# A four-layer gated cross-attention stack on one core: earlier norms at five layer boundaries, reordered ends of the causal layers, and a quantized feed-forward run in units

**Trace summary.** The page is one execution under the profiler, slowest core; times in us unless marked ns, Lnnn a source line. Parts: engine busy times, 40 slices in busy tenths (PEclk is TensorE's granted clock), DMA queues, the critical chain, the costliest instruction groups (busy, mean ns, idle before and its releaser), DMA issues.

```text
span 1783.0 us, 33294 instructions
## 1 busy us (share of the span) xinstructions
PE 1638.3 (92%) x12645; PEld 1352.7 (76%) x12645; DVE 753.5 (42%) x2673; ACT 683.7 (38%) x2168; POOL 240.9 (14%) x376
## 2 busy tenths in 40 slices
PE   7999989889999999998699978889999999999987
PEld 5787877688987777775488966768987777777765
DVE  2534454421026667753011137761124443444466
ACT  2614422322017666644123316643234442444322
POOL 2022100000001111111311123146000000000000
PEclk9999999899999999898599989979999999999988
DMA  9500011349310101300599810226930001000000
GB/s 314 188 1 2 1 39 35 107 152 302 53 45 7 51 2 56 115 1 1 195 330 314 276 38 22 96 76 197 296 129 1 1 1 36 1 1 1 1 1 21
DMA packets 103257, 156.45 MB, mean 88 GB/s; under 512 B 12231, under 2 KB 80959, under 8 KB 102535
## 3 DMA queue, kind: packets, MB, share of 16 engines
q1 hardware_dynamic: 97515, 143.53, 24.8%
q0 software_dynamic: 3552, 9.18, 1.5%
q10 hardware_dynamic: 2048, 1.84, 0.3%
HBM read 147.31 MB, written 11.67 MB: 89 GB/s over the span
## 4 chain that ended last, share of the span: by engine, by line
PE 67%; ACT 7%; DVE 6%; issue 3%; DMA 2%; POOL 1%; SPq 0%; DVEq 0%; ACTq 0%; POOLq 0%
PE psum L539 42%; PE psum L608 5%; PE psum L592 5%; ACT arena L809 4%; PE psum L632 4%; PE psum L886 3%; PE psum L508 2%; DMA moe_b<-in_moe_b 1%; POOL token_rows L1169 1%; PE psum L873 1%; PE psum L1610 1%; PE psum L1611 1%; PE psum L640 1%; ACT arena L532 1%; ACT arena L821 1%
## 5 line engine op out<-in xcount | busy, mean ns | idle before, releaser
L809 ACT ACTIVATE arena<-arena,rowmin 112x375 f32<-112x375 f32 (+1 forms) x584 | 292.9, 509 | 180.3 <-DVE rowmin L726 180.1
L539 PE MATMUL psum<-arena,region 128*128 128x112 f32 (+2 forms) x1920 | 322.8, 326 | 5.4 <-DMA arena<-in_ctxT 1.9
L539 PEld LDWEIGHTS psum<-arena,region 128*128 128x128 f32 x1920 | 261.1, 196 | 66.8 <-issue 3.9
L539 PE MATMUL psum<-region,arena 128*125 128x128 f32 (+5 forms) x1696 | 245.6, 297 | 10.1 <-DVE arena L2193 3.9
L539 PEld LDWEIGHTS psum<-region,arena 128*125 128x125 f32 (+2 forms) x1696 | 208.4, 184 | 46.3 <-issue 21.5
L608 PEld LDWEIGHTS psum<-identity,arena 112*125 112x125 f32 (+1 forms) x1240 | 143.2, 178 | 62.7 <-ACT arena L821 17.2
L608 PE MATMUL psum<-identity,arena 112*125 112x112 f32 (+1 forms) x1240 | 169.6, 280 | 18.2 <-ACT arena L821 5.1
L539 PE MATMUL psum<-arena 128*128 128x128 f32 (+4 forms) x896 | 140.3, 316 | 0.5 <-DMA moe_b<-in_moe_b 0.5
L539 PEld LDWEIGHTS psum<-arena 128*128 128x128 f32 (+2 forms) x896 | 126.1, 192 | 12.1 <-issue 1.6
L592 PE MATMUL psum<-arena 32*112 32x375 f32 (+3 forms) x912 | 134.1, 482 | 0.5 <-DVE arena L704 0.4
L508 PE MATMUL psum<-identity 128*128 128x128 f32 x936 | 118.6, 284 | 16.3 <-DMA token_rows<-arena,token_slots 13.4
(11 more groups left out here) (265 smaller groups left out, 1893.7 us busy)
## 6 DMA issues: line engine op xcount, KB each, us to landing
stream<-in_moe_w SPq DMA_DIRECT2D x36, 1024.0 KB, 7.4
arena<-in_moe_w SPq DMA_DIRECT2D x36, 1024.0 KB, 7.3
arena<-in_ctxT SPq DMA_DIRECT2D x32, 375.0 KB, 4.6
stream<-in_e_wg SPq DMA_DIRECT2D x8, 512.0 KB, 4.3
stream<-in_e_wu SPq DMA_DIRECT2D x8, 512.0 KB, 5.4
stream<-in_e_wd SPq DMA_DIRECT2D x8, 512.0 KB, 6.3
region<-in_e_wg SPq DMA_DIRECT2D x8, 512.0 KB, 7.5
region<-in_e_wu SPq DMA_DIRECT2D x8, 512.0 KB, 8.1
```

Source lines behind the costliest of these rows:

```text
L539: last = pe.matmul(dst, l, r, start=(i == 0), stop=(i == n - 1))
L809: last = act.activation(e, e, ACT.Exp, bias=rowmin[:, j, n:n + 1], scale=-1.0, accum_out=rowsum[:, j, h:h + 1])
```

**Starting point.**

| | us |
|---|---|
| time before (median of 3; 1778.26 to 1780.99) | 1778.86 |
| profiled execution, its own time | 1784.46 |
| profiled execution, span of its records | 1783.0 |
| TensorE multiplications busy (92% of the span, the useless ones counted) | 1638.3 |
| TensorE weight loads busy | 1352.7 |
| VectorE busy (42%) | 753.5 |
| ScalarE busy (38%) | 683.7 |
| GpSimd busy (14%) | 240.9 |

**Reference program.**

```python
def _layernorm(x, axis=-1, eps=1e-05):
    m = jnp.mean(x, axis=axis, keepdims=True)
    v = jnp.var(x, axis=axis, keepdims=True)
    return (x - m) / jnp.sqrt(v + eps)
...
        # _L2_ffn_ref
        for l in range(L):
            x = x + _attn(_ln(x, ln1_w[l], ln1_b[l]), wq[l], wk[l], wv[l], wo[l], bq[l], bk[l], bv[l], bo[l])
            h = _ln(x, ln2_w[l], ln2_b[l])
            moe = _token_moe if l % 2 == 0 else _seq_moe
            x = x + moe(h, gate_w[l], gate_b[l], e_w1[l], e_b1[l], e_w2[l], e_b2[l])
        return x
...
        # _L3_ffn_ref
        def act_quant(x):
            scale = 127.0 / jnp.clip(jnp.max(jnp.abs(x), axis=-1, keepdims=True), EPS, None)
            q = jnp.clip(jnp.round(x * scale), -128.0, 127.0) / scale
            return x + jax.lax.stop_gradient(q - x)
...
        g = bitlinear(x, w_gate)
        u = bitlinear(x, w_up)
        h = jnp.square(jax.nn.relu(g)) * u
        return bitlinear(h, w_down)
...
    x = x + jnp.tanh(g_xattn[2]) * _L2_xattn_ref(_layernorm(x, axis=-1), ...)
    x = x + jnp.tanh(g_ffn[2]) * _L2_ffn_ref(_layernorm(x, axis=-1), ...)
    x = x + jnp.tanh(g_xattn[3]) * _L3_xattn_ref(_layernorm(x, axis=-1), ...)
    x = x + jnp.tanh(g_ffn[3]) * _L3_ffn_ref(_layernorm(x, axis=-1), ...)
```

**Modification.**

1. At five boundaries (l0x to l0f, l0f to l1x, l1x to rt, sh to l2x, l2x to f0) the norm of the next phase's first group stands ahead of the last group's additions in VectorE's program. At l2x to f0 the two norms in a row are applied as one, with a scale that GpSimd computes from the variance.
2. In f0, TensorE's transposes and products that add the chosen experts' second bias (`add_gate_bias`) stand behind the routing products for both groups; in f1, the first group's stand behind the first expert's hidden products. ScalarE's copies move with them.
3. At f0 to f1, the gathered expert outputs have a semaphore for each lane, and additions and statistics go lane by lane.
4. In f1, the mean over rows for the gate comes from products with a column of 1/112 on the normed rows, and no longer from a reduction of the transposed, scaled rows.
5. In l3f, the work goes through in 16 units (group, lane, half) that use three pairs of banks in turn; the first group's norm and quantization stand between steps of the last attention, the second group's between the first group's hidden units, and the rest of the first group's between the second group's units.

The norm of the first group for l0f with its memset, that of the other boundaries, and the rest, cut to its core (`x_norm`, `x_stats`, `norm_rstd` and `add_gated` are unchanged):

```diff
+        hqT = [three(stream[:, j * 4 * T:(j + 1) * 4 * T].bitcast(BF16), 8) for j in range(LANES)]
+        n = 16 * T
+        h_rows = [[w[0:T, :] for w in wide], [stream[0:T, n + j * FF:n + (j + 1) * FF] for j in range(LANES)]]
+        n += LANES * FF
+        x_rows = [[stream[0:T, n + j * 2 * C:n + j * 2 * C + C] for j in range(LANES)], xn]
+        x_steps = [[stream[0:T, n + j * 2 * C + C:n + (j + 1) * 2 * C] for j in range(LANES)], y]
+        assert n + LANES * 2 * C <= 8192
+        assert off["w"] + 1024 + 20 * LANES <= LB
+        tinies = [tiny, three(arena[0:T, off["w"] + 1024:off["w"] + 1024 + 20 * LANES], 20)]
+        gate_bank, up_bank, turn_bank, down_bank = [bank[5], bank[0], bank[2]], [bank[6], bank[1], bank[3]], bank_bf[4], bank[7]
...
+            def rstds_twice(group):
+
+                of, n = slice(group * LANES, (group + 1) * LANES), 3 + 5 * group
+                a, b = tiny[:, 15, :], tiny[:, 18, :]
+                g.wait_ge(s_xrstd, use["f0"] + group + 1)
+                g.tensor_tensor(a, x_rstd[:, of], x_rstd[:, of], ALU.mult).then_inc(s_half, 1)
+                g.wait_ge(s_half, n + 1)
+                g.tensor_tensor(b, a, x_mv[:, :, 1], ALU.mult).then_inc(s_half, 1)
+                g.wait_ge(s_half, n + 2)
+                g.tensor_scalar(a, b, EPS, None, ALU.add).then_inc(s_half, 1)
+                g.wait_ge(s_half, n + 3)
+                g.tensor_tensor(b, a, minus_half[0:T, :], ALU.pow).then_inc(s_half, 1)
+                g.wait_ge(s_half, n + 4)
+                g.tensor_tensor(tiny[:, 16 + group, :], b, x_rstd[:, of], ALU.mult).then_inc(s_half, 1)
+
+            p = p_l2x
+            x_rstds(g, use["l2x"] + 1, 1)
+            attend_gpsimd(g, a2, p, 0)
+            x_rstds(g, use["l2x"] + 2, 0)
+            rstds_twice(0)
+            attend_gpsimd(g, a2, p, 1)
             x_rstds(g, use["f0"] + 1, 1)
+            rstds_twice(1)
...
-                keep_gate_rows(p, l, 0)
                 gate_exp(p, 1)
-                keep_accs(p, 0)
                 if l == 1:
                     for n in range(ITERS * SEQ_ITEMS):
                         seq_gelu(n)
-                        if n == 1:
-                            keep_gate_rows(p, l, 1)
-                            keep_accs(p, 1)
+                        if n < ITERS:
+                            keep_gate_rows(p, l, n)
+                            keep_accs(p, n)
                     continue
                 act.wait_ge(s_rmm, 1)
                 act.copy(count, bank[0][:, 0:T]).then_inc(s_route, 1)
-                keep_gate_rows(p, l, 1)
-                keep_accs(p, 1)
+                for it in range(ITERS):
+                    keep_gate_rows(p, l, it)
+                    keep_accs(p, it)
...
+            def turn_second(it):
+                p = p_f[1]
+                keep_busy(pe, bank_t[3], 14)
+                for j in range(LANES):
+                    pe.wait_ge(*p["normed"].at(0, NORM_A2 + it, j))
+                    for c in range(KC):
+                        last = pe.matmul(bank[7][:, j * KC + c:j * KC + c + 1], xn[j][:, c * P:(c + 1) * P],
+                                         tiny[:, 14, 0:1], start=True, stop=True)
+                last.then_inc(p["hmean_sum"].sem, 1)
+                for j in range(LANES):
+                    for c in range(KC):
+                        last = pe.transpose(turned_second(j, c), xn[j][:, c * P:(c + 1) * P], ident[0:T, 0:T])
+                    last.then_inc(p["turned"].sem, 1)
...
                 if l == 1:
                     items = ITERS * SEQ_ITEMS
+                    pe.wait_ge(*p["g_val"].at(1, 0, LANES - 1))
                     pair_hidden(0)
+                    add_gate_bias(p, l, 0)
...
-                add_gate_bias(p_f[0], 0, 1)
+                for i in range(ITERS):
+                    add_gate_bias(p_f[0], 0, i)
...
+            def gate_up_of(u):
+
+                it, j, h = u // UNITS, u % UNITS // 2, u % 2
+                if h == 0:
+                    pe.wait_ge(*p["xq_ready"].at(it, 0, j))
+                if u >= 3:
+                    pe.wait_ge(*p["h_part"].at(0, 0, u - 3))
+                elif u:
+                    pe.wait_ge(*p_l3x["x_added"].at(ITERS - 1, 0, 2 * u - 1))
+                for dst, w in ((gate_bank[u % 3], w_tg), (up_bank[u % 3], w_tu)):
+                    last = matmuls(pe, dst[0:T, :], [(xqT[j][:, c, :], w[:, c, h * 512:(h + 1) * 512])
+                                                     for c in range(KC)])
+                last.then_inc(p["g_u_out"].sem, 1)
+
+            def turn_hidden(it, j):
+                if j:
+                    pe.wait_ge(*p["q2T_ready"].at(it, 0, j - 1))
+                else:
+                    pe.wait_ge(*(p["q2T_ready"].at(0, 0, LANES - 1) if it else p["xq_ready"].at(1, 0, LANES - 1)))
+                pe.wait_ge(*p["quantized"].at(0, 2 + it, j))
+                for c in range(8):
+                    last = pe.transpose(turn_bank[:, c * T:(c + 1) * T], hq[j][:, c * P:(c + 1) * P],
+                                        ident_bf[0:T, 0:T])
+                last.then_inc(p["q2_turned"].sem, 1)
+
+            def down_of(it, j):
+                if it or j:
+                    pe.wait_ge(*p["x_added"].at(it, 0, j - 1))
+                pe.wait_ge(*p["q2T_ready"].at(it, 0, j))
+                matmuls(pe, down_bank[0:T, 0:C], [(hqT[j][:, c, :], w_td[:, c, :]) for c in range(8)])\
+                    .then_inc(p["proj_out"].sem, 1)
+
             pe.wait_ge(s_tern, 9)
-            for it in range(ITERS):
-                p = p_l3f
-                pe.wait_ge(*end["l3x"])
-                keep_busy(pe, bank_s[3], 20)
-                for j in range(LANES):
-                    pe.wait_ge(*p["q_ready"].at(it, 0, j))
-                    for c in range(KC):
-                        last = pe.transpose(bank_bf[4 + j][:, c * T:(c + 1) * T],
-                                            qx[j][:, c * P:(c + 1) * P], ident_bf[0:T, 0:T])
-                    last.then_inc(p["turned"].sem, 1)
-                for h in range(2):
-                    for j in range(LANES):
-                        if h == 0:
-                            pe.wait_ge(*p["xq_ready"].at(it, 0, j))
-                        else:
-                            pe.wait_ge(*p["h_part"].at(it, 0, j))
-                        for dst, w in ((bank_s[j], w_tg), (bank_t[j], w_tu)):
-                            last = matmuls(pe, dst[0:T, :], [(xqT[j][:, c, :], w[:, c, h * 512:(h + 1) * 512])
-                                                             for c in range(KC)])
-                        last.then_inc(p["g_u_out"].sem, 1)
-                pe.wait_ge(*p["g_relu"].at(it, 1, LANES - 1))
-                keep_busy(pe, bank_s[3], 28)
-                for j in range(LANES):
-                    pe.wait_ge(*p["q_ready"].at(it, 1, j))
-                    for c in range(8):
-                        last = pe.transpose(bank_bf[j][:, c * T:(c + 1) * T], hq[j][:, c * P:(c + 1) * P],
-                                            ident_bf[0:T, 0:T])
-                    last.then_inc(p["q2_turned"].sem, 1)
-                for j in range(LANES):
-                    pe.wait_ge(*p["q2T_ready"].at(it, 0, j))
-                    matmuls(pe, bank_t[j][0:T, 0:C], [(hqT[j][:, c, :], w_td[:, c, :]) for c in range(8)])\
-                        .then_inc(p["proj_out"].sem, 1)
+            for u in range(UNITS):
+                gate_up_of(u)
+            pe.wait_ge(*p["xq_ready"].at(0, 0, LANES - 1))
+            keep_busy(pe, bank[4], 20)
+            turn_quantized(1)
+            for u in range(UNITS, UNITS + 3):
+                gate_up_of(u)
+            turn_hidden(0, 0)
+            gate_up_of(UNITS + 3)
+            gate_up_of(UNITS + 4)
+            down_of(0, 0)
+            turn_hidden(0, 1)
+            gate_up_of(UNITS + 5)
+            gate_up_of(UNITS + 6)
+            down_of(0, 1)
+            turn_hidden(0, 2)
+            gate_up_of(UNITS + 7)
+            down_of(0, 2)
+            turn_hidden(0, 3)
+            down_of(0, 3)
+            pe.wait_ge(*p["h_part"].at(0, 0, UNITS + 5))
+            keep_busy(pe, bank[0], 20)
+            for j in range(LANES):
+                turn_hidden(1, j)
+                if j:
+                    down_of(1, j - 1)
+            down_of(1, LANES - 1)
...
+                if it == ITERS - 1:
+                    v.memset(lanes[:, :, off["e"]:off["e"] + 4 * T].rearrange("p j (i t) -> p j i t", t=T)[:, :, :, 0:1], 0.0)\
+                        .then_inc(s_set, LANES)
+                    v.wait_ge(*p["residual"].at(it, 0, LANES - 1))
+                    x_norm(v, "l0f", p_l0f, 0, lambda j: xn[j])
...
+                if it == ITERS - 1:
+                    x_norm(v, "l1x", p_l1x, 0, lambda j: xn[j])
                 for j in range(LANES):
                     v.wait_ge(*p["proj_out"].at(it, 0, j))
                     v.wait_ge(*p["sig"].at(it, 0, j))
```

(160 more changed lines are left out.)

353 lines of the change are left out of this document (187 added, 166 removed).

**Outcome.** New time over old: 0.9696, so faster.

| | before | after |
|---|---|---|
| time, median (lowest to highest), us | 1778.86 (1778.26 to 1780.99) | 1725.08 (1724.32 to 1726.26) |
| ratio, 95% interval | | 0.9696 (0.9679 to 0.9713) |
| profiled execution: span, us | 1783.0 | 1723.4 |
| granted clock, mean of the span | 0.948 | 0.961 |
| VectorE busy, us | 753.5 | 741.0 |

The change takes 53.8 us off the median, 3.0%. The two profiled executions lie 59.6 us apart, since the one of before took 1784.46 us, 5.6 us above its median.

The account below looks back on a forecast made before the run. TensorE was taken to bound the middle of every phase, so only phase ends, where it idles or turns useless products, could gain. The terms summed to 54.5 us, less 5 us held back: 1729 us, range 1714 to 1745 us.

Parts of the forecast that it names:

- the quantized feed-forward: Last stage, l3f: overlapping units make VectorE the limit at 46 us; stage 55 us for 77.5 us, 22 us less.
- The bias products of the first causal layer: f0: without them ahead, routing, scatter and expert loads come 8 us earlier; they fit into the wait for scattered rows.
- Four boundaries, 8 us: Boundaries other than into the first causal layer: one norm of four lanes, 1.4 us, and some start-up leave the path.
- The boundary into the causal layers, 6.5 us: l2x to f0: first transposes start about 6.5 us after the last addition; the merged, earlier norm gives 6.5 us.
- The exit of the second causal layer: f1: 2 us from starting sequence experts before bias products, and 4 us from the mean by products over two groups.
- the order of the bias products: f1: starting the sequence experts before the bias products gives 2 us.
- the mean by products: f1: saves most of a wait of 2.8 us in each of two groups, 4 us.
- Tokens lane by lane, 4 us: f0 to f1: adding tokens lane by lane hides most of 3.25 us of additions and a set of statistics.
- 5 us held back: Taken off the summed gain for last-attention stalls by inserted VectorE work and a lower clock where useless products go.

**Why the prediction was right, and where it was not.**

The forecast was 1729 us with a range of 1714 to 1745 us; the kernel took 1725.08 us, after 1778.86 us before. The sum came out near, 3.9 us too small a gain, but four of its parts were wrong by more than that or nearly as much, in both directions. Their errors cancelled, so the nearness of the total is partly luck. The terms are measured in one trace of each kernel, and these two traces lie 59.6 us apart where the medians lie 53.8 us apart.

**The main cause.** The kernel became faster because it stopped standing still at the ends of its phases, and the largest such place was the quantized feed-forward: with it alone put back the kernel took 1745.48 us, 20.4 us more. The forecast was 22 us, as a stage of 55 us in place of 77.5 us, bound by VectorE. The stage took 56.5 us, and VectorE was busy for 47.0 us of it (forecast 46; 5.9 us of its work went under the attention instead of 8 us, and some 4 us were saved instead of 3 us). Most of this is overlap: with only the first group's norm and quantization moved back behind the last additions the kernel took 1729.59 us, 4.5 us more, so some 16 us belong to the units, by subtraction.

**The bias products of the first causal layer.** The forecast was that taking them off the way to the routing gives 8 us and that they fit into the wait for the scattered rows. The rows came 9.0 us earlier, and with the order alone put back they came 6.6 us later after the projection ahead of them, and the kernel took 1729.3 us. The products fitted into the wait: behind them TensorE was idle for 9.8 us more, until the scattered rows came. That step held.

**Four boundaries, 8 us: the step that failed.** The prediction took it that the norm's 1.4 us and some start-up leave the path at each. The norm did leave it, but the four gave 1.7 us in all in this trace, and 2.9 to 4.3 us in the traces of five kernels with the same code there. At two of them (into the first feed-forward and into the third attention) this trace lost 1.3 and 1.7 us; over all six traces the first lay between 1.3 us lost and 0.3 us gained, and the second lost 0.5 to 1.7 us. There the end of the norm was not the last thing waited for: behind the earlier transpositions stand waits of 4.1 us for VectorE's mixing (0.7 us before) and of 2.5 us for the context's transfer (1.5 us before). The change had also taken useless products away, and with the longer rest TensorE's granted clock was 0.83 in the stretch of the first feed-forward, so that 48 products, which started 2.4 us earlier than before, took 10.3 us in place of 7.2 us (8.7 to 9.9 us in the other five traces). With 48 useless product instructions put into these two rests the products took 7.2 us again, the first boundary gave back 3.0 us and the second 1.8 us against this trace, and the kernel took 1721.96 us. At the boundary into the routing only 1.0 us was left: the second group's transpositions now wait 3.0 us for their norm, where they waited 2.2 us. For the two places with the longer rests, this agrees with what the Trainium skill says in "TensorE: Matmul & The Clock Gate", under "What's actually happening": "the default state is throttled, and activity releases the throttle."

**The boundary into the causal layers, 6.5 us: too small.** It gave 11.2 us. The transpositions start 6.8 us earlier after the projection, as forecast. The rest goes with the clock again, this time in the kernel's favour: between 700 and 764 us the granted clock was 0.87 before, and between 700 and 750.5 us it was 0.97 after. That the clock is the cause here was read from the traces and not tried by itself.

**The exit of the second causal layer: too small, and for another reason.** The forecast was 2 us for the order of the bias products and 4 us for the mean by products (over two groups). The order gave nothing (31.7 us for the exit with the old one, 32.8 us with the new one). The exit and the expert products behind it gave 9.6 us, and 8.7 us of them come from a part of the change that the prediction did not count: in the step that adds the bias, two identity products of 512 columns stand ahead of the gate products, in place of four of 256 that alternate with them. With that alone put back the kernel took 1730.41 us. The mean by products was not tried by itself. In the first group the way from its projection to the next group's got 0.1 to 1.7 us shorter (seven traces), and in the second group everything but the bias step gave 1.6 us (42.0 us from the projection to the long row of expert products, against 43.6 us before). So the mean and the order together gave some 2 to 3 us in place of 6 us. The Trainium skill gives 128x512 as the largest moving operand, in "TensorE: Matmul & The Clock Gate", in the table at its head; the trace shows the merged products with 512 columns (112x512).

**Tokens lane by lane, 4 us.** This gave 3.3 us up to the first projection. The last gathered rows were no longer followed by eight additions, but the transpositions now waited for useless products, of which the change had put 90 instructions here in place of 60: they ran from 1024.85 to 1038.0 us, while the first two lanes' norm was done at 1034.7 us and the other two's at 1036.0 us.

**5 us held back** for stalls in the last attention and for a lower clock where useless products go. The stalls did not come: the attention's two groups took 364.4 us before and 364.3 us after, so the work placed between its steps cost nothing. The lower clock did come, at the boundaries above; there it is part of what they fell short by, 6.3 us, which these 5 us nearly made up for in the sum.

**What to carry to other kernels.**

Work that a norm or a quantization needs can go in front of the last additions of a phase wherever its input is ready, but ask for each boundary what TensorE waits for next; if that is a transfer or another operation of VectorE, the gain is a longer rest, and the clock may take more than it. When such an edit removes or outruns useless products, size them anew to end where the next real product can start. A serial chain over lanes that three engines share is worth turning into units, and its lower bound is the busy time of the busiest engine (47.0 us of 56.5 us here).

**What the runs showed of the hardware.**

- The clock can cost time in a stage that an edit doesn't touch. With the bias step per lane again, the row of 688 expert products behind it took 104.67 us in place of 101.85 us, at a granted clock of 0.97 in place of 1.00. It took 101.85 us in all six traces with the merged bias step.
- The same code differs by 2 us between executions: from the last projection of l3x to the end it took 73.0 us in the profiled execution of the changed kernel, and 70.8 to 70.9 us in three kernels with the same feed-forward (the old order of the bias products, the old bias step, the added useless products). In that stretch, eight products of 512 columns took 3.38 us in the changed kernel (from 1690.11 us, granted clock 0.56) and 1.93 us in the kernel with the added useless products (from 1689.08 us). Also, the token experts' stage took 166.3 to 169.9 us for the same code; the cause stays open.
- Useless products do not always run at full clock themselves: in the changed kernel 40 of their instructions took 4.63 us in the middle of the feed-forward (from 1676.12 us) and 6.30 us ahead of its tail (granted clock 0.72), where they also held up transpositions that could have started 4.1 us earlier. Taking these 40 away left the kernel at 1723.31 us, which doesn't differ clearly from 1725.08 us.
